# Softmax of an attention stage: exponentials of whole units after a GpSimd subtraction, or of single heads with the maximum as bias

## The chip, the cores and the metric

The kernel runs on one core of one Trainium2 chip. The metric is the device time of one execution in microseconds (us), as the median over several runs. TensorE, VectorE, ScalarE and GpSimd each work through an instruction queue of their own; SyncE issues most of the DMA transfers.

## The reference, cut to what matters

The program is a stack of two gated cross-attention blocks and two feed-forward blocks over 16 batches of 128 tokens, 512 wide. The change lies in the second attention, which has 16 heads of 32 and a causal mask:

```python
def _layernorm(x, axis=-1, eps=1e-05): ...
def _mha(q, k, v):                       # HEADS = 16, hd = 32
    scores = jnp.einsum('bhqd,bhkd->bhqk', qh, kh) / math.sqrt(hd)
    scores = jnp.where(causal[None, None], scores, jnp.asarray(MASKED_BIAS, scores.dtype))   # -10000
    attn = jax.nn.softmax(scores, axis=-1)
    out = jnp.einsum('bhqk,bhkd->bhqd', attn, vh)
...
x = x + jnp.tanh(g_xattn[0]) * _L0_xattn_ref(_layernorm(x), ctx_2048, ctx_2048)
x = x + jnp.tanh(g_ffn[0])   * _L0_ffn_ref(_layernorm(x), ...)      # silu(z w1) * (z w2), then w3
x = x + jnp.tanh(g_xattn[1]) * _L1_xattn_ref(_layernorm(x), ctx_2048, ctx_2048)
x = x + jnp.tanh(g_ffn[1])   * _L1_ffn_ref(_layernorm(x), ...)      # 8 experts, best 2, and a shared one
```

The queries are the normalised tokens, the keys and the values are the context. So for every batch, head and query the softmax needs a row maximum over 128 keys, 128 exponentials and their sum.

## The kernel before

The first part of the program (weights, first attention) ends at about 514 us and is not touched. The rest, `tokens_block`, works through four groups of four batches. In group g it interleaves two things: the attention of group g, and the first feed-forward block of group g+1 (groups 0 to 2 have it; the last group, 3, has none to interleave). After its attention each group goes through routing, a shared expert and a scatter of its rows; after the last group all rows are worked through by expert.

The attention of a group is cut into 16 units. A unit is one batch and four of its heads, so its scores are a tile of 128 queries by 4 heads by 128 keys, 128x512 numbers. Every engine has its order of work written out by hand, and waits on counting semaphores.

- **TensorE** computes the scores of four units at once (`scores`, L1664: 32 matmuls, one PSUM bank per unit), in step 2 of every four, before that step's own work. For unit u it turns the probabilities (`unit_turned`, L1679: four transposes into the one bank `pT_ps`), and multiplies the turned probabilities of the unit before with the values (`unit_mixed`, L1692). After four units `back` (L1702) turns the batch's result back, through `pT_ps` too. Between the units it runs the feed-forward products `first_a` (before the step) and `first_b` (after the first step) of a block k; there are 11 blocks (`F0`) for 16 units, and `units_of(k)` gives block k one or two units: (0,1), (2), (3,4), (5), (6,7), (8), (9,10), (11), (12,13), (14), (15). `first_a` of block k+1 waits for the VectorE instruction `silu` (L1319) of block k.
- **VectorE** in step i masks unit i+2 (`masked`, L1341: scale, and the minimum with a causal cap), takes its row maxima (`maximum`, L1348), copies the turned probabilities of unit i out of PSUM if i is even (`copy_probs`, L1359), and sums the probabilities of unit i (`denominators`, L1353). Then come layer-norm pieces (`third_stats` L899, `ln3.normal` L914), the feed-forward's `silu` and `hidden` (L1319, L1325), and after every batch `attended` (L1363 to L1374), which divides by the sums.
- **GpSimd** subtracts the maximum from the masked scores in place (`shift`, L1244), two units ahead. Between these lie the low halves of the feed-forward's hidden rows (`lo`, L1239), `add_attended` (L1249), the layer norm's `rsqrt` (L909, L910), and in group 2 the issue of the expert weights (L1219), three DMAs per block.
- **ScalarE** takes the exponentials of unit i+1 in step i (`probs`, L1913: one ACTIVATE of 128x512), copies the turned probabilities of unit i if i is odd (`copy_probs`, L1919), and `copy_mixed` (L1923) moves a batch's product out of PSUM. Ahead of the step come `first_tanh` (L1892) and `first_hi` (L1896) of the block. In group 0 it also issues eight DMAs that blank the sorted rows (`blank_rows`, L1903). The exponentials of unit 0 wait for the group before to have scattered its rows, as they share a buffer, and an activation-table load stands ahead of them.

The masked scores have three buffers, the maxima two, the probabilities two, and `pT_ps` one.

Of the kernel before, what the change touches and what calls it, by code (L numbers as in the profile page):

```python
# [25 lines left out]
P = 128  # L26
# [974 lines left out]
def tokens_block(nc, T, dram, first, rows):  # L1001
# [21 lines left out]
    with ExitStack() as ctx:  # L1023
# [47 lines left out]
        for g in (1, 2, 3):  # L1071
# [49 lines left out]
                 "a_done b_done tanh_done silu_done h_done hi_done lo_done out_done ffn0_done "  # L1121
                 "s_done s_used m_done shifted p_done den_done pt_done pt_copied pt_copied_act mixed o_done ot_copied back_done attn_done "
                 "logits_done sig_done picked weighed ranked placed row_done scattered "
# [78 lines left out]
        def _(pool):  # L1202
            caps = Chain(pool, T["pool_links"])
            caps.link(pool.memset(cap[:, :], UNMASKED))
            caps.link(pool.affine_select(out=cap[:, :], in_=cap[:, :], compare_op=ALU.is_ge, fill=MASKED,
                                      base=0, pattern=[[-1, P]], channel_multiplier=1))
# [33 lines left out]

            def shift(g, u):
                pool.wait_ge(s["m_done"], g * UNITS + u + 1)
                m = sm[u % 3]
                pool.tensor_tensor(m[:, :, :], m[:, :, :], top[u % 2][:, :].unsqueeze(2).to_broadcast([P, 4, P]),  # L1244
                                   ALU.subtract).then_inc(s["shifted"], 1)

            def add_attended(g, b):
# [14 lines left out]
            for g in range(GROUPS):  # L1262
                ffn = g + 1 < GROUPS
                for u in range(2):
                    shift(g, u)
                for c in range(F0):
                    for n, i in enumerate(units_of(c)):
                        if i + 2 < UNITS:
                            shift(g, i + 2)
                        if n == 0 and c > 0 and ffn:  # L1270
                            lo(g + 1, c - 1)
                    if g == GROUPS - 2 and c < E:
                        if c == 0:
                            pool.wait_ge(s["t1_done"], (GROUPS - 1) * TT)
                        expert_weights(c)
                    if c in (4, 7):
                        add_attended(g, (c - 4) // 3)
                    if c == F0 - 1 and ffn:
                        lo(g + 1, c)
                    if c in (6, 8, 10):  # L1280
                        ln3.rsqrt(pool, g, c // 2 - 3)
                ln3.rsqrt(pool, g, 3)
                if ffn:
                    for t in range(TT):
                        ln2.rsqrt(pool, g + 1, t)
                if g == 1:
                    first.divide(pool, 3)
                for t in range(TT):
                    z_rest(g, t)
                if g == 1:  # L1290
                    for t in range(TT):
                        first.norm.rsqrt(pool, 3, t)
                for i in range(2 * TT):
                    scatter(g, i)
# [9 lines left out]
        def _(dve):  # L1304
# [31 lines left out]

            def masked(g, u):
                dve.wait_ge(s["s_done"], g * TT + u // 4 + 1)
                if u >= 3:
                    dve.wait_ge(s["p_done"], g * UNITS + u - 2)  # L1340
                dve.scalar_tensor_tensor(out=sm[u % 3][:, :, :], in0=s_ps[u % 4][:, :].rearrange("p (j k) -> p j k", j=4), scalar=SCALE,  # L1341
                                         in1=cap[:, :].unsqueeze(1).to_broadcast([P, 4, P]),
                                         op0=ALU.mult, op1=ALU.min).then_inc(s["s_used"], 1)

            def maximum(g, u):
                dve.wait_ge(s["s_used"], g * UNITS + u + 1)
                wait(dve, s["p_done"], g * UNITS + u - 1)
                dve.tensor_reduce(top[u % 2][:, :], sm[u % 3][:, :, :], AX, ALU.max).then_inc(s["m_done"], 1)  # L1348

            def denominators(g, u):  # L1350
                b, j = divmod(u, 4)
                dve.wait_ge(s["p_done"], g * UNITS + u + 1)
                dve.tensor_reduce(den[:, b, 4 * j:4 * j + 4], pr[u % 2][:, :, :], AX, ALU.add).then_inc(s["den_done"], 1)  # L1353

# [6 lines left out]
            def attended(g, b):  # L1361
                dve.wait_ge(s["den_done"], g * UNITS + (4 * b + 4))
                c.link(dve.reciprocal(rden[:, b % 2, :], den[:, b, :]))  # L1363
# [17 lines left out]
            def step(g, i):  # L1381
# [3 lines left out]
                if i % 2 == 0:  # L1385
                    copy_probs(g, i)
                denominators(g, i)
                b, k = divmod(i, 4)
# [487 lines left out]
        def _(act):  # L1876
# [29 lines left out]
            def probs(g, u):  # L1906
                if u == 0 and g > 0:

                    act.wait_ge(s["scattered"], 16 * 2 * TT * g)
                act.wait_ge(s["shifted"], g * UNITS + u + 1)  # L1910
                wait(act, s["pt_done"], g * UNITS + u - 1)
                wait(act, s["den_done"], g * UNITS + u - 1)
                act.activation(pr[u % 2][:, :, :], sm[u % 3][:, :, :], ACT.Exp).then_inc(s["p_done"], 1)  # L1913

# [155 lines left out]
```

## Time and profile before

| | |
|---|---|
| time, median of 3 runs | 1184.43 us (1183.9 to 1185.59) |
| the profiled execution's own time | 1182.64 us |
| its span, first to last instruction | 1180.8 us |
| mean granted TensorE clock | 0.915 of full speed |
| busy: TensorE, VectorE, ScalarE, GpSimd | 991.0, 858.0, 630.5, 532.4 us |

The profile is one execution recorded on the chip. Its views are: busy time in chosen stretches, with the granted TensorE clock as a share of full speed; groups of instructions by line with their count, sum and mean duration; waits, as idle time of an engine and the instruction that ended it; the chain of waits that ended last; and the instructions in order of time. Line numbers are those of the kernel before. "Idle before" in square brackets is the time that the engine stood still ahead of the instruction, and the arrow names what released it.

### The profile page before, as it was taken

What the parts mean: (1) busy time and instruction counts of PE and PEld (TensorE: products, weight loads), DVE (VectorE), ACT (ScalarE), POOL (GpSimd) and SP (SyncE); (2) the same over time, 40 slices, a digit from 0 to 9 for tenths busy, and PEclk for the clock granted to TensorE, in tenths of its full rate; (3) what the DMA queues carried; (4) which work ended last, traced back from release to release, by engine and by line L of the source; (5) the groups of instructions that cost most, each with busy time, mean ns of one, the idle gap of its engine ahead of it and who ended that gap; (6) DMA issues with size and microseconds to landing.
All of it is one profiled execution on the core that took longest, in us unless ns stands there. A gap on an engine that the chain in (4) does not pass through costs nothing. (4 is left out here: it accounts for less than half of the span.)

```text
span 1180.8 us, 20262 instructions
## 1 busy us (share of the span) xinstructions
PE 991.0 (84%) x7310; PEld 449.3 (38%) x7340; DVE 858.0 (73%) x1325; ACT 630.5 (53%) x1069; POOL 532.4 (45%) x744
## 2 busy tenths in 40 slices
PE   6698869999999997886687599899888996697993
PEld 3244512222222221242243245444444454453551
DVE  8989779999999996744575464697688746854553
ACT  6699638889888886931022134442443343252440
POOL 5600426767675653114523233454477534433550
PEclk9899959999999998999798898999899987668996
DMA  5030043545444346149049970711039502003437
GB/s 183 10 99 1 27 143 101 165 130 162 137 138 157 111 141 145 51 108 183 6 99 217 210 158 13 168 38 36 1 83 151 90 5 85 1 14 98 133 114 284
DMA packets 110440, 123.88 MB, mean 105 GB/s; under 512 B 17651, under 2 KB 85382, under 8 KB 110342
## 3 DMA queue, kind: packets, MB, share of 16 engines
q1 hardware_dynamic: 72230, 69.44, 21.5%
q0 software_dynamic: 20576, 35.18, 11.5%
q10 hardware_dynamic: 17536, 17.97, 7.9%
q8 instruction: 60, 0.98, 0.4%
q14 instruction: 38, 0.31, 0.1%
HBM read 75.57 MB, written 54.05 MB: 110 GB/s over the span
## 5 line engine op out<-in xcount | busy, mean ns | idle before, releaser
L737 DVE TENSOR_REDUCE maxima<-score_ps 128x2 f32<-128x1024 f32 x256 | 298.2, 1221 | 35.0 <-PE score_ps L775 34.5
L853 ACT ACTIVATE exp<-score_t_ps 128x512 f32<-128x512 f32 x512 | 278.4, 598 | 55.5 <-PE score_t_ps L793 44.9
L818 PE MATMUL mix_ps<-exp,weights_then_stacks 128*32 128x256 f32 x2048 | 173.6, 412 | 10.9 <-ACT mixed L867 10.9
L1244 POOL TENSOR_TENSOR masked<-masked,max 128x512 f32<-128x512 f32 x64 | 66.7, 1042 | 110.8 <-DVE max L1348 110.7
L1892 ACT ACTIVATE silu<-bank 128x512 f32<-128x512 f32 x44 | 26.2, 597 | 168.7 <-PE bank L1628 124.4
L775 PE MATMUL score_ps<-weights_then_stacks 48*128 48x512 f16 x512 | 102.3, 395 | 14.7 <-DMA weights_then_stacks<-pieces_dram 6.9
L793 PE MATMUL score_t_ps<-weights_then_stacks 49*128 49x512 f16 x512 | 101.7, 393 | 6.6 <-DMA weights_then_stacks<-maxima_rows 3.4
L818 PEld LDWEIGHTS mix_ps<-exp,weights_then_stacks 128*32 128x32 f32 x2048 | 56.9, 149 | 108.7 <-issue 51.7
L399 PE MATMUL nf_acc<-w_step,w_diag 128*128 128x512 bf16 (+1 forms) x264 | 59.3, 377 | 15.4 <-POOL w_diag L270 9.8
L1653 PE MATMUL bank<-w3T,tile_rows 128*128 128x512 bf16 x248 | 69.8, 379 | 0.7 <-issue 0.5
L1679 PE MATMUL bank<-ident,probs 128*128 128x128 f32 x256 | 46.6, 312 | 28.1 <-ACT probs L1913 18.5
L1628 PE MATMUL bank<-z_t_hi,w1T 128*128 128x512 f16 x132 | 54.2, 410 | 16.6 <-DVE silu L1319 15.2
L793 PEld LDWEIGHTS score_t_ps<-weights_then_stacks 49*128 49x128 f16 x512 | 25.5, 93 | 109.3 <-ACT exp L853 78.9
L1913 ACT ACTIVATE probs<-masked 128x512 f32<-128x512 f32 x64 | 39.8, 626 | 41.0 <-DVE den L1353 23.3
L399 PE MATMUL nf_acc<-experts,w_diag 128*128 128x512 bf16 (+1 forms) x264 | 58.1, 373 | 4.2 <-DVE experts L317 3.9
L1298 POOL DMA_INDIRECT results_dram<-w2T,goes_to x39 | 38.4, 985 | 49.3 <-ACT w2T L1984 42.6
L1341 DVE SCALAR_TENSOR_TENSOR masked<-bank,causal_cap 128x512 f32<-128x512 f32 x64 | 43.7, 683 | 22.8 <-PE bank L1664 22.8
L909 POOL TENSOR_TENSOR ln_tmp<-ln_mean_variance,ln_const 128x1 f32<-128x1 f32 x48 | 10.5, 218 | 104.8 <-DVE ln_mean_variance L903 104.6
L446 ACT ACTIVATE experts<-weights_then_stacks,w_turns 128x1408 bf16<-128x1408 bf16 x36 | 49.9, 1457 | 9.7 <-DVE weights_then_stacks L309 9.7
L1319 DVE SCALAR_TENSOR_TENSOR silu<-silu,bank 128x512 f32<-128x512 f32 x44 | 29.8, 677 | 34.3 <-ACT silu L1892 34.3
L1628 PE MATMUL bank<-z_t_lo,w1T 128*128 128x512 f16 x132 | 53.9, 408 | 0.0
L446 ACT ACTIVATE w_step<-weights_then_stacks,w_turns 128x1408 bf16<-128x1408 bf16 x36 | 49.8, 1456 | 5.7 <-DVE weights_then_stacks L309 5.7
(247 smaller groups left out, 2055.1 us busy)
## 6 DMA issues: line engine op xcount, KB each, us to landing
sorted_dram<-zeros ACTq DMA_DIRECT2D x8, 2193.0 KB, 32.0
weights_then_stacks<-pieces_dram SPq DMA_DIRECT2D x128, 96.0 KB, 2.3
mix_dram<-mixed SPq DMA_DIRECT2D x32, 256.0 KB, 2.4
pieces_dram<-tile_rows POOLq DMA_DIRECT2D x28, 256.0 KB, 2.8
experts<-in_e_w POOLq DMA_DIRECT2D x24, 256.0 KB, 5.4
w1T<-sorted_dram SPq DMA_DIRECT2D x39, 129.0 KB, 2.2
weights_then_stacks<-in_ctx_v SPq DMA_DIRECT2D x16, 256.0 KB, 3.5
v_ctx<-in_ctx SPq DMA_DIRECT2D x4, 1024.0 KB, 5.6
```

The costliest lines, as they stand in the source:

```text
L399: ins = pe.matmul(acc[i % 2][:, a:a + w], diag[:, j, :], step[i % 2][:, j, a:a + w], start=(n == 0), stop=(n == STEPS - 1))
L446: act.activation(step[i % 2][:, MORE + j, :], wn[:, columns(i)], ACT.Sign, bias=turns[:, j:j + 1]).then_inc(signs_ready, 1)
L737: dve.tensor_reduce(both, sps[s % 2][:, :, :], AX, ALU.max).then_inc(s_used, 1)
L775: ins = pe.matmul(sps[s % 2][:, a, :], qs[g % 4][rows, hh, t * P:(t + 1) * P], ks[g % 4][rows, hh, :], start=True, stop=True)
L793: pe.matmul(stp[use_t(g, s, a) % BANKS][:, :], ks[g % 4][rows, hh, t * P:(t + 1) * P], qs[g % 4][rows, hh, :], start=True, stop=True).then ...
L818: ins = pe.matmul(mix_ps[32 * j:32 * j + 2 * R, cols], vt[b % 2][:, t, :, 4 * (g % 2) + j], ex[2 * t + j % 2][:, j // 2, cols], start=(r = ...
L853: act.activation(ex[s][:, a, :], stp[u % BANKS][:, :], ACT.Exp, scale=0.25).then_inc(st_used, 1)
L1244: pool.tensor_tensor(m[:, :, :], m[:, :, :], top[u % 2][:, :].unsqueeze(2).to_broadcast([P, 4, P]), ALU.subtract).then_inc(s["shifted"], 1)
L1341: dve.scalar_tensor_tensor(out=sm[u % 3][:, :, :], in0=s_ps[u % 4][:, :].rearrange("p (j k) -> p j k", j=4), scalar=SCALE, in1=cap[:, :].u ...
L1628: ins = pe.matmul(out[:, :], T[w][:, c, k * P:(k + 1) * P], z[:, c, :], start=(c == 0 and i == 0), stop=(c == CT - 1 and i == 1))
L1653: ins = pe.matmul(out_ps[t][:, :], p[:, t * P:(t + 1) * P], T["w3T"][:, f, :], start=(f == 0 and p is hidden_hi[0]), stop=(f == F0 - 1 and ...
L1679: ins = pe.transpose(pT_ps[:, j * P:(j + 1) * P], pr[u % 2][:, j, :], T["ident32"][:, :])
```

## The change

The exponentials are taken per head, by four ACTIVATEs of 128x128 in place of one of 128x512. Each has the head's row maximum as its bias, one number per partition, and gives the head's sum through ScalarE's accumulator. So the subtraction on GpSimd and the sums on VectorE go. The sign of the masked scores is turned round (the cap is negated, minimum becomes maximum, and the maximum becomes a minimum) since the bias is added: exp(-m + min m). The semaphores of the two removed steps go with them; `attended` waits for the exponentials of its batch.

```diff
             for g in range(GROUPS):
                 ffn = g + 1 < GROUPS
-                for u in range(2):
-                    shift(g, u)
                 for c in range(F0):
-                    for n, i in enumerate(units_of(c)):
-                        if i + 2 < UNITS:
-                            shift(g, i + 2)
-                        if n == 0 and c > 0 and ffn:
-                            lo(g + 1, c - 1)
+                    if c > 0 and ffn:
+                        lo(g + 1, c - 1)
...
-                dve.scalar_tensor_tensor(out=sm[u % 3][:, :, :], in0=s_ps[u % 4][:, :].rearrange("p (j k) -> p j k", j=4), scalar=SCALE,
+                dve.scalar_tensor_tensor(out=sm[u % 3][:, :, :], in0=s_ps[u % 4][:, :].rearrange("p (j k) -> p j k", j=4), scalar=-SCALE,
                                          in1=cap[:, :].unsqueeze(1).to_broadcast([P, 4, P]),
-                                         op0=ALU.mult, op1=ALU.min).then_inc(s["s_used"], 1)
+                                         op0=ALU.mult, op1=ALU.max).then_inc(s["s_used"], 1)
...
-                dve.tensor_reduce(top[u % 2][:, :], sm[u % 3][:, :, :], AX, ALU.max).then_inc(s["m_done"], 1)
-
-            def denominators(g, u):
-                b, j = divmod(u, 4)
-                dve.wait_ge(s["p_done"], g * UNITS + u + 1)
-                dve.tensor_reduce(den[:, b, 4 * j:4 * j + 4], pr[u % 2][:, :, :], AX, ALU.add).then_inc(s["den_done"], 1)
+                dve.tensor_reduce(top[u % 2][:, :], sm[u % 3][:, :, :], AX, ALU.min).then_inc(s["m_done"], 1)
...
-                dve.wait_ge(s["den_done"], g * UNITS + (4 * b + 4))
+                dve.wait_ge(s["p_done"], g * UNITS + (4 * b + 4))
...
-                denominators(g, i)
...
-                act.wait_ge(s["shifted"], g * UNITS + u + 1)
+                act.wait_ge(s["m_done"], g * UNITS + u + 1)
                 wait(act, s["pt_done"], g * UNITS + u - 1)
-                wait(act, s["den_done"], g * UNITS + u - 1)
-                act.activation(pr[u % 2][:, :, :], sm[u % 3][:, :, :], ACT.Exp).then_inc(s["p_done"], 1)
+                b, j = divmod(u, 4)
+                for k in range(4):
+                    ins = act.activation(pr[u % 2][:, k, :], sm[u % 3][:, k, :], ACT.Exp, bias=top[u % 2][:, k:k + 1], scale=-1.0,
+                                         accum_out=den[:, b, 4 * j + k:4 * j + k + 1])
+                ins.then_inc(s["p_done"], 1)
```

## Rows read from the trace of the kernel before

**Rows 1.** Busy time of the four attention stages; columns: stretch, length, engines, TensorE clock, DMA.

```profile
605.00:700.00 95.00, 70.26 (x485) 34.25 (x486) 55.37 (x92) 27.19 (x50) 33.09 (x33) 0.86 1.05 202
750.00:815.00 65.00, 60.60 (x478) 31.05 (x480) 53.05 (x89) 28.23 (x51) 31.83 (x32) 0.97 0.33 64
868.00:938.00 70.00, 61.06 (x488) 31.03 (x487) 57.03 (x93) 28.80 (x51) 51.03 (x58) 1.00 0.76 113
984.00:1036.00 52.00, 33.83 (x331) 21.46 (x326) 42.71 (x74) 17.66 (x29) 21.34 (x24) 0.63 0.10 31
```

**Rows 2.** TensorE's instructions after idle time in group 1's attention, by time.

```profile
762.65 0.39 PE L1628 MATMUL bank<-z_t_hi,w1T 128*128 128x512 f16 x1 [0.54 <-DVE silu L1319]
...
785.80 0.39 PE L1628 MATMUL bank<-z_t_hi,w1T 128*128 128x512 f16 x1 [1.06 <-DVE silu L1319]
...
797.84 0.39 PE L1628 MATMUL bank<-z_t_hi,w1T 128*128 128x512 f16 x1 [0.65 <-DVE silu L1319]
```

**Rows 3.** The same in group 2's attention.

```profile
872.38 0.66 PE L1679 MATMUL bank<-ident,probs 128*128 128x128 f32 x4 [2.81 <-ACT probs L1913]
881.81 0.39 PE L1628 MATMUL bank<-z_t_hi,w1T 128*128 128x512 f16 x1 [0.55 <-DVE silu L1319]
...
906.55 0.39 PE L1628 MATMUL bank<-z_t_hi,w1T 128*128 128x512 f16 x1 [2.65 <-DVE silu L1319]
...
920.34 0.39 PE L1628 MATMUL bank<-z_t_hi,w1T 128*128 128x512 f16 x1 [2.17 <-DVE silu L1319]
```

**Rows 4.** VectorE's waits in group 2: sum in us, times, longest.

```profile
DVE ln_stats L899 <- POOL x_state L1249: 1.7, 2, 1.5
...
DVE z L914 <- POOL ln_rstd L910: 1.1, 1, 1.1
```

**Rows 5.** Groups of instructions by line, 600 to 1040 us: busy us, mean ns, idle before.

```profile
L1353 DVE TENSOR_REDUCE den<-probs 128x4 f32<-128x512 f32 x64 | 43.2, 676 | 0.0
...
L1913 ACT ACTIVATE probs<-masked 128x512 f32<-128x512 f32 x64 | 39.8, 626 | 41.0 <-DVE den L1353 23.3 <-POOL masked L1244 17.6
...
L1959 ACT ACTIVATE probs<-z,route_weight 128x512 bf16<-128x512 f32 x24 | 15.3, 709 | 1.0 <-DVE probs L1468 1.0
```

**Rows 6.** ScalarE's lines with a pointer bias (L446) and of few columns (L1962); ns min/median/max.

```profile
L446 ACT ACTIVATE w_step<-weights_then_stacks,w_turns x36: 1451/1454/1469, 9.4 to 123.1; 128x1408 bf16<-128x1408 bf16 x36
...
L1962 ACT ACTIVATE route_score<-bank x4: 198/198/198, 723.5 to 1048.6; 128x32 f32<-128x32 f32 x4
```

**Rows 7.** Units 3 and 4 of group 1, by time: exponentials, copy, transposes.

```profile
765.60 0.62 ACT L1913 ACTIVATE probs<-masked 128x512 f32<-128x512 f32 x1
766.12 0.59 ACT L1919 ACTIVATE probs<-bank 128x512 f32<-128x512 f32 x1
...
767.01 0.60 PE L1679 MATMUL bank<-ident,probs 128*128 128x128 f32 x4
```

**Rows 8.** The start of group 2's attention, by time.

```profile
869.30 1.04 POOL L1244 TENSOR_TENSOR masked<-masked,max 128x512 f32<-128x512 f32 x1 [0.86 <-DVE max L1348]
...
870.40 1.28 ACT L1913 ACT_TABLE_LOAD   x1 [3.90 <-issue]
```

**Rows 9.** The score matmuls of group 3's third and fourth batch, by time.

```profile
1004.65 2.09 PE L1664 MATMUL bank<-k_t,z_t 32*128 32x128 f32 x32
...
1017.33 2.09 PE L1664 MATMUL bank<-k_t,z_t 32*128 32x128 f32 x32
```

**Rows 10.** The chain of waits that ended last, end of group 3's attention: start, length, work.

```profile
1032.66 1.10 PE bank L1679 x4
...
1034.43 0.70 PE bank L1692 x8
1035.15 0.61 ACT z L1923
1035.81 1.13 PE bank L1702 x4
1037.03 0.70 DVE z L1367
```

More of the change, by code:

```diff
@@ L1121, in tokens_block @@
                  "a_done b_done tanh_done silu_done h_done hi_done lo_done out_done ffn0_done "
-                 "s_done s_used m_done shifted p_done den_done pt_done pt_copied pt_copied_act mixed o_done ot_copied back_done attn_done "
+                 "s_done s_used m_done p_done pt_done pt_copied pt_copied_act mixed o_done ot_copied back_done attn_done "
                  "logits_done sig_done picked weighed ranked placed row_done scattered "
@@ L1203, in _ @@
             caps = Chain(pool, T["pool_links"])
-            caps.link(pool.memset(cap[:, :], UNMASKED))
-            caps.link(pool.affine_select(out=cap[:, :], in_=cap[:, :], compare_op=ALU.is_ge, fill=MASKED,
+            caps.link(pool.memset(cap[:, :], -UNMASKED))
+            caps.link(pool.affine_select(out=cap[:, :], in_=cap[:, :], compare_op=ALU.is_ge, fill=-MASKED,
                                       base=0, pattern=[[-1, P]], channel_multiplier=1))
@@ L1239, in lo @@
                 pool.tensor_tensor(hidden_lo[c], hf[c % 2][:, :], hidden_hi[c], ALU.subtract).then_inc(s["lo_done"], 1)
[L1241 to L1245, printed above, removed]
             def add_attended(g, b):
```

## Prediction

> **What bounds the kernel now.** The change touches only the four attention stages, so I read the busy times of these four stretches first [rows 1]. The reader is to see three kinds of stage. In groups 1 and 2 TensorE is busy for 60.6 of 65 and 61.1 of 70 us at nearly full clock: it sets the pace, and only its gaps can be won. In group 0 the DMA engines are full (share 1.05) and TensorE is busy for 70 of 95: ScalarE is held while it issues the blanking DMAs, and the rest waits for ScalarE. In group 3, without feed-forward work, TensorE idles for a third at a clock of 0.63, and VectorE is the fullest, 42.7 of 52 us. ScalarE is never above 44%.
>
> Next come TensorE's gaps in groups 1 and 2, in order of time [rows 2, 3]. Most are one wait: `first_a` of the next block stands until VectorE has done `silu`. In step i VectorE issues mask, maximum, copy and the sums of unit i ahead of `silu`, so one sum lies in each of these gaps. Group 2's two long gaps hold a second wait: VectorE itself stands 1.5 and 1.1 us for `add_attended` and `rsqrt` on GpSimd [rows 4], which queue there behind subtractions and expert DMAs.
>
> Then the groups by line [rows 5]: 64 sums of 0.676 us on VectorE, 64 exponentials of 0.626 on ScalarE, which wait 23.3 us behind sums and 17.6 behind subtractions.
>
> **What goes.** 16 sums per group, 10.8 us of VectorE, and 16 subtractions of 1.04 us of GpSimd [rows 8]. Per gap the sum is worth the smaller of gap and 0.68 us. Group 1: 0.54 + 0.68 + 0.65 = 1.9. Group 2: 0.55, then 2.65 less at most 0.68 + 1.5, and 2.17 less at most 0.68 + 1.1, as GpSimd's queue no longer holds the subtractions that wait for late maxima: 0.55 + 2.2 + 1.8 = 4.5. In group 0 the gaps belong to ScalarE's issue; I count nothing, the blanking DMAs cover it.
>
> **What an exponential costs now.** No row has an ACTIVATE of 128 columns with a pointer operand, or an accumulator read. Two pointer-operand rows give a slope: 1454 ns at 1408 columns and 709 at 512 [rows 5, 6], 0.83 ns a column, so 128 columns take 0.39 us, of which 0.28 is fixed. The next ACTIVATE starts 0.10 before the one ahead ends (765.60 + 0.62 against 766.12 [rows 7]), so heads without the read follow each other every 0.29: 1.16 a unit. The read lies between nothing and a whole fixed part, 0.28 a head, which makes 2.29 a unit. I take the nearest row, the ACTIVATE of few columns, 0.198 long and so 0.10 of the queue [rows 6]: 0.39 a head, **1.56 us a unit** where one exponential held 0.52, and 1.66 until the probabilities are done where it was 0.63. ScalarE gains 16 x 1.04 = 17 us a group, to about 45 of 65 us: not the fullest.
>
> The Trainium skill speaks against splitting (ScalarE: Activation LUTs, What ACT_TABLE_LOAD costs): an ACTIVATE with a pointer bias has 280 ns of fixed cost whatever its length. The rows' 0.28 agrees; by its figures the four would take 4 x 387 - 3 x 93 = 1.27 us without reads, about 0.1 more than by the rows.
>
> **The latency of a unit** hardly moves: from maximum to finished exponentials it was subtraction, hand-over and exponential (1.04 + 0.1 + 0.63 = 1.8), and it is 0.06 + 1.66 = 1.7. What is late next is what stands behind the exponentials in ScalarE's queue: the copy of odd units. In a block with two units TensorE has only `first_b` between their transposes, and the second transposes need both the second unit's exponentials and the first's copy. In block (3,4) the exponentials start at 765.60, the copy 1.56 later, ending after 0.59 and 0.05 of hand-over at 767.80; TensorE was there at 767.01 [rows 7]: 0.8 lost. In (12,13) the first unit's copy is VectorE's, and only the exponentials count: 765.60 + 1.66 + 0.05 in the same position, 0.3 lost. In (6,7) and (9,10) the score matmuls stand in between (2.09 us at the lower clock [rows 9], half that here), which covers it; blocks of one unit have a whole `first_a`. So 1.1 per group in 1 and 2, and 0.3 in group 0, whose last blocks come after the blanking.
>
> **Starts.** The first exponentials wait for maximum, scatter and table load (1.28). Without the subtraction the load can start 1.13 earlier, and the exponentials end 1.03 later: nothing. But in group 2 the scatter may not be done: it had landed by 870.40 at the latest [rows 8]. If only then, 1.0 is lost; I take the middle, 0.5.
>
> **Group 3.** VectorE loses 4 x 0.68 of the 12.68 us from one score block to the next [rows 9], but ScalarE's queue takes the pace. Walked from the end of the third batch's scores, with durations of [rows 5, 7, 9, 10] (mask and maximum 0.7 each): unit 8's exponentials 1.5 to 3.2, copy of unit 7 to 3.8, transposes to 4.9, mixing to 5.55, `copy_mixed` to 6.2, `back` to 7.3, division to 8.05, unit 9's transposes to 9.1, mixing to 9.8, next scores to 11.9: 0.8 won. The batch before is held by exponentials and copy of unit 5 and 6 and wins nothing; the last one, to its division, takes 16.3 where it was 1037.03 - 1019.42 = 17.6: 1.3 won. Total 2.0.
>
> **The sum**: group 0 +0.3; group 1 -1.9 + 1.1 = -0.8; group 2 -4.5 + 1.1 + 0.5 = -2.9; group 3 -2.0: **-5.4 us**, on the profiled execution's 1182.64 some 1177.2. That execution is 1.8 below the median; against the median the forecast is **1179.0 us**.
>
> Bounds. Read free: 0.4 instead of 1.1 in the pairs, starts 0.5 shorter in three groups, group 3 a further 0.9: about -10, 1174.4. Read at 0.28: stalls 1.5 + 1.0 + 0.5 (now (9,10) too) in groups 1 and 2, 1.0 in group 0, starts 0.65 later, scatter late, group 3 +3.4: 1.0 + 1.8 + 0.2 + 3.4 = +6.4, 1190.8.
>
> **Rivals.**
> - *ScalarE becomes the bound (slower).* The accumulator read stands in line with its full fixed part; place: the copies behind the exponentials in blocks (3,4) and (9,10), and group 3's chain. 1190.8 at a unit of 2.29; between -5.4 at 1.56 and +6.4 at 2.29 it turns at about 1.9 us a unit. For it: no row prices the read. Against: ACTIVATEs overlap [rows 7]. Chance 0.17.
> - *The gaps stay (same).* Another wait ends just after the sum: the next mask waits for scores, `hidden` for its product, and GpSimd's `add_attended` for its own DMAs. With half of the 6.4 us of gaps: -2.2, and with group 3 at nothing -0.2: 1184.2. Against: no second wait is seen behind 0.65 or 1.06 [rows 2]. Chance 0.22.
> - *Group 0 pays (slower).* If the blanking queue runs dry between issues, ScalarE's extra 1.04 over units 3 to 11, nine times, comes on top: 9.4 - 5.4 = +4, 1188.4. Against: DMA share 1.05 throughout [rows 1]. Chance 0.05.
> - *The clock (little won).* TensorE's idle time at group 2's start grows from 2.81 [rows 3] to some 3.3 us or more; the stage ran at 1.00 [rows 1]. If it falls to 1.2 GHz there, the transposes take 1.10 [rows 10] for 0.66, 0.4 lost, and that ratio over the next 3 us of products is some 1.8 more (an estimate): 2.2 lost, 1181.2. Group 3 shows such a fall (0.63). The Trainium skill (TensorE: Matmul & The Clock Gate, Part 1: The HAM clock gate) says that the half rate is the default and activity releases it. Chance 0.06.
>
> The forecast itself holds 0.50, from about 1176 to 1182.
>
> **How the numbers follow.** A measurement tells 0.2%, 2.4 us, from no change. Faster: the forecast's 0.50 and the clock's 0.04 = 0.54. Same: 0.22, the rest of the clock 0.02 and the turn of the first rival 0.03 = 0.27. Slower: 0.14 + 0.05 = 0.19. The range reaches from the cheap end to most of the dear one: 1174.5 to 1189.5.
>
> **What would show it.** Right: exponentials of about 0.39 with reads of about 0.2 behind them, a unit of 1.5 to 1.7 us from first to last; no idle time of TensorE before `first_a` in group 1, under 0.6 in group 2; a new wait of 0.8 for the copy L1919 in block (3,4); group 0's last blanking issue ending where it did; group 3's score blocks some 11.9 apart. Wrong: units above 1.9 us, TensorE waiting for exponentials in most blocks, or gaps before `first_a` of the old size.

## The result: 7 to 11.5 us won where 5.4 were forecast, and the profile after

Medians of four runs each on one chip: 1172.78 us (1171.9 to 1174.36) after, 1184.24 us (1183.9 to 1185.59) before, ratio 0.9903, 95% interval 0.9885 to 0.992. Two further sets of the same kernel gave 0.9926 (0.9898 to 0.9955) and 0.9939 (0.9912 to 0.9965), so the gain lies between 7 and 11.5 us. The forecast of 1179.0 was too high and its range (1174.5 to 1189.5) did not hold the time. The profiled execution took 1171.9 us (span 1170.1, granted clock 0.922).

One execution is not enough to say where the time went: untouched parts of this program differ by some us between executions of one kernel. So the stages are taken from two profiles of the kernel before (the one shown, and run g1) and three of the kernel after (the one shown, and runs e1 and h1). A stage of group g runs from its first score matmul (group 0), or from the first matmul of the shared expert's output of the group before, to that matmul of its own group; group 3's ends with the first transposes of the third layer norm behind the attention.

| stage | before, two profiles | after, three profiles | difference of means | forecast |
|---|---|---|---|---|
| to the first scores | 600.7, 606.4 | 604.7, 601.7, 604.5 | +0.1 | 0 |
| group 0 | 135.2, 133.2 | 129.3, 132.2, 129.6 | -3.8 | +0.3 |
| group 1 | 120.7, 120.5 | 120.3, 120.6, 119.6 | -0.5 | -0.8 |
| group 2 | 118.0, 118.0 | 115.3, 117.3, 115.0 | -2.1 | -2.9 |
| group 3 | 63.2, 62.9 | 59.0, 59.1, 58.9 | -4.0 | -2.0 |
| rest | 143.1, 142.8 | 141.5, 142.4, 142.3 | -0.9 | 0 |

Groups 1 and 2 came out near the forecast. Group 3 won twice what it was given, in every profile. Group 0 was given a small loss and won.

The four attention stages in the profile after, busy time by engine as in [rows 1] (TensorE, its weight loads, VectorE, ScalarE, GpSimd; the last three numbers are TensorE's clock, the DMA share and GB/s):

```profile
605.00:700.00 95.00, 72.15 (x525) 35.59 (x519) 49.72 (x82) 42.84 (x162) 16.62 (x17) 0.87 1.04 204
745.00:810.00 65.00, 60.05 (x481) 30.80 (x479) 46.37 (x77) 43.17 (x161) 15.50 (x16) 0.97 0.34 67
860.00:932.00 72.00, 64.79 (x537) 34.42 (x537) 50.22 (x84) 47.24 (x169) 37.95 (x45) 0.98 0.75 114
978.00:1030.00 52.00, 33.70 (x343) 22.20 (x344) 34.98 (x62) 33.48 (x144) 4.73 (x8) 0.69 0.10 31
```

VectorE and GpSimd are emptier, ScalarE goes from 28.2 to 43.2 us of group 1's 65: not the fullest, as forecast. The new exponentials by line (duration min/median/max in ns):

```profile
L1898 ACT ACTIVATE probs<-masked,max x256: 384/389/403, 609.3 to 1020.4; 128x128 f32<-128x128 f32 x128
L1898 ACT ACTIVATION_READ_ACCUMULATOR probs<-masked,max x256: 185/189/198, 609.7 to 1020.7; 128x1 f32 x128
```

The estimate was 0.39 and 0.198 us. The queue shows what a unit holds, in block (3,4) of group 1 from the copy of unit 3 to the copy of the mixed rows (start, length, by time):

```profile
764.26 0.58 ACT L1906 ACTIVATE probs<-bank 128x512 f32<-128x512 f32 x1
764.74 0.39 ACT L1898 ACTIVATE probs<-masked,max 128x128 f32<-128x128 f32 x1
765.03 0.19 ACT L1898 ACTIVATION_READ_ACCUMULATOR probs<-masked,max 128x1 f32 x1
765.12 0.39 ACT L1898 ACTIVATE probs<-masked,max 128x128 f32<-128x128 f32 x1
...
766.28 0.58 ACT L1910 ACTIVATE z<-bank 128x512 f32<-128x512 f32 x1
```

Heads follow each other every 0.385 us, a unit holds the queue for 766.28 - 764.74 = 1.54 us (forecast 1.56). TensorE's instructions after idle time in group 1, by time, where [rows 2] stood:

```profile
749.59 1.12 PE L1663 MATMUL bank<-ident,probs 128*128 128x128 f32 x4 [2.71 <-ACT probs L1898]
...
764.98 0.63 PE L1663 MATMUL bank<-ident,probs 128*128 128x128 f32 x4 [0.69 <-ACT probs L1906]
...
771.11 0.63 PE L1686 MATMUL bank<-ident,z 128*128 128x128 f32 x4 [0.69 <-ACT probs L1906]
...
783.18 0.66 PE L1686 MATMUL bank<-ident,z 128*128 128x128 f32 x4 [0.59 <-ACT z L1910]
```

The three gaps ahead of `first_a` are gone. In their place TensorE waits 0.69 us for the copy of unit 3, as forecast (0.8), and twice more, which was not: the turning back of a batch (L1686) waits for the copy of its last odd unit and for the copy of mixed rows, which stand behind longer exponentials too. Group 2 has the same three (887.08, 893.21, 905.29), and none of its gaps ahead of `first_a`. Its start, ScalarE and then TensorE (the first fence in order of time, the second busy time from the first transposes to the second scores):

```profile
866.93 1.28 ACT L1898 ACT_TABLE_LOAD   x1 [2.77 <-issue]
869.64 0.40 ACT L1898 ACTIVATE probs<-masked,max 128x128 f32<-128x128 f32 x1 [1.44 <-DMA sorted_dram<-probs,route_place_number]
```

```profile
871.34:877.97 6.63, 6.63 (x33) 3.00 (x33) 3.95 (x6) 4.10 (x18) 0.00 (x0) 0.74 0.45 67
```

and the same stretch of the kernel before, which is not among its rows:

```profile
872.38:877.32 4.94, 4.94 (x33) 2.52 (x33) 4.76 (x8) 2.18 (x4) 1.22 (x2) 1.00 0.00 0
```

The exponentials stand 1.44 us for the scatter, TensorE idles for 4.13 us where it was 2.81 [rows 3], and then its granted clock is 0.74 instead of 1.00: the same 33 matmuls take 6.63 us for 4.94. The scores of the second batch come 3.0 us later, 2.7 to 3.4 us over the three profiles after (13.4 to 14.1 us from the first for 10.8). The rest of the loop, 58.1 us before, takes 54.1.

### The profile page after: what moved, and what is told of

It is laid out like the page before. It is cut to its first block and busy times, and to the rows that moved or that the text cites. A ratio compares the mean times of both kernels' runs of the same rounds, so it can differ in the third digit from the quotient of the medians.

```text
span 1170.1 us, 20579 instructions
## 1 busy us (share of the span) xinstructions
PE 986.6 (84%) x7310; PEld 446.3 (38%) x7340; DVE 819.3 (70%) x1261; ACT 692.5 (59%) x1517; POOL 465.2 (40%) x680
## 5 line engine op out<-in xcount | busy, mean ns | idle before, releaser
L818 PE MATMUL mix_ps<-exp,weights_then_stacks 128*32 128x256 f32 x2048 | 173.6, 412 | 10.7 <-ACT mixed L867 10.7
L775 PE MATMUL score_ps<-weights_then_stacks 48*128 48x512 f16 x512 | 102.4, 396 | 17.7 <-DMA weights_then_stacks<-pieces_dram 10.0
L1898 ACT ACTIVATE probs<-masked,max 128x128 f32<-128x128 f32 x256 | 98.9, 390 | 13.1 <-DVE max L1338 11.6
L1239 POOL TENSOR_TENSOR tile_rows<-hidden,tile_rows 128x512 f16<-128x512 f32 x20 | 23.1, 1155 | 119.7 <-ACT tile_rows L1880 119.7
L909 POOL TENSOR_TENSOR ln_tmp<-ln_mean_variance,ln_const 128x1 f32<-128x1 f32 x48 | 10.4, 216 | 134.6 <-DVE ln_mean_variance L903 134.4
L1308 DVE SCALAR_TENSOR_TENSOR silu<-silu,bank 128x512 f32<-128x512 f32 x44 | 29.9, 680 | 37.6 <-ACT silu L1876 37.5
L446 ACT ACTIVATE experts<-weights_then_stacks,w_turns 128x1408 bf16<-128x1408 bf16 x36 | 49.9, 1456 | 8.2 <-DVE weights_then_stacks L309 8.2
L446 ACT ACTIVATE w_step<-weights_then_stacks,w_turns 128x1408 bf16<-128x1408 bf16 x36 | 49.8, 1456 | 6.7 <-DVE weights_then_stacks L309 6.7
```

What stands on the lines that cost most here:

```text
L446: act.activation(step[i % 2][:, MORE + j, :], wn[:, columns(i)], ACT.Sign, bias=turns[:, j:j + 1]).then_inc(signs_ready, 1)
L775: ins = pe.matmul(sps[s % 2][:, a, :], qs[g % 4][rows, hh, t * P:(t + 1) * P], ks[g % 4][rows, hh, :], start=True, stop=True)
L818: ins = pe.matmul(mix_ps[32 * j:32 * j + 2 * R, cols], vt[b % 2][:, t, :, 4 * (g % 2) + j], ex[2 * t + j % 2][:, j // 2, cols], start=(r = ...
L1898: ins = act.activation(pr[u % 2][:, k, :], sm[u % 3][:, k, :], ACT.Exp, bias=top[u % 2][:, k:k + 1], scale=-1.0, accum_out=den[:, b, 4 * j ...
```

## The experiments

Ratios are to the kernel before, run on the same chip in the same set, with 95% intervals.

**e1, the change again**, beside e2 to e4.

> The changed kernel once more, unaltered. Theory A (the change itself brings all of the 11.5 us): again 1171.5 to 1174.5 us, and group 0, from its first score matmul to group 1's, again 139 us. Rival (part of it is chance of one execution: the clock's phase in the router stages, the transfers of the first part): the stages that the change doesn't touch differ from the first profile of the changed kernel by some us, the first part by up to 4 us, and group 0 takes 141 to 145 us.

Measured: 1174.3 us for 1183.9, 0.9926 (0.9898 to 0.9955). Group 0, from its first scores to group 1's, took 142.1 us where the first profile has 139.2, as the rival had it.

**e2, the accumulator only.** The sums go to four plain exponentials; the subtraction stays on GpSimd.

```diff
-                act.activation(pr[u % 2][:, :, :], sm[u % 3][:, :, :], ACT.Exp).then_inc(s["p_done"], 1)
+                for k in range(4):
+                    ins = act.activation(pr[u % 2][:, k, :], sm[u % 3][:, k, :], ACT.Exp,
+                                         accum_out=den[:, b, 4 * j + k:4 * j + k + 1])
```

> One half of the change: four exponentials per unit with the sums from the accumulator, no sums on VectorE; the subtraction stays on GpSimd and there is no bias. Theory V (the gain comes from VectorE's queue): most of it is here, 1175 to 1179 us, no idle time of TensorE before the feed-forward products. Theory G (it comes from the subtraction's latency and GpSimd's queue): subtraction and longer exponentials now lie behind each other, 1.1 us more per unit, so 1183 to 1189 us.

Measured: 1183.08 us, 1.0 (0.9979 to 1.0022): nothing, as theory G had it.

**e3, the bias only.** Four exponentials with the bias; the sums stay on VectorE.

```diff
-                    ins = act.activation(..., bias=top[u % 2][:, k:k + 1], scale=-1.0, accum_out=den[...])
+                    ins = act.activation(..., bias=top[u % 2][:, k:k + 1], scale=-1.0)
...
+                dve.tensor_reduce(den[:, b, 4 * j:4 * j + 4], pr[u % 2][:, :, :], AX, ALU.add).then_inc(s["den_done"], 1)
```

> The other half: four exponentials per unit with the maximum as bias, no subtraction on GpSimd; the sums stay on VectorE, no accumulator. Theory V: VectorE's queue is as full as before and waits for later exponentials, 1183 to 1188 us, the idle time before the feed-forward products back at 2 to 5 us per group. Theory G: most of the gain is here, 1174 to 1178 us.

Measured: 1180.89 us, 0.9981 (0.9953 to 1.0009), between the two theories. Neither half is worth what the whole is.

**e4, both removals without ScalarE's price.** One exponential per unit; subtraction and sums are left out (the denominators are 1).

```diff
+            c.link(dve.memset(den[:, :, :], 1.0))
...
-                for k in range(4):
-                    ins = act.activation(..., bias=top[u % 2][:, k:k + 1], scale=-1.0, accum_out=den[...])
+                act.activation(pr[u % 2][:, :, :], sm[u % 3][:, :, :], ACT.Exp).then_inc(s["p_done"], 1)
```

> Leaves out the subtraction and the sums altogether (the exponentials are of the unshifted scores, and the sums are taken as one); one exponential of 128x512 per unit as before. It has what the change takes away and not what it adds. If ScalarE's four exponentials cost what the stalls in the changed kernel's profile add up to (0.7 + 0.7 + 0.6 in groups 1 and 2, some 3 at group 2's start, 1 to 2 in group 3): 1163 to 1168 us. If ScalarE's work is hidden: 1171 to 1173 us, as the changed kernel.

Measured: 1157.76 us, 0.9789 (0.9753 to 0.9825), under both expectations. So the change wins 25 us by what it removes and gives 16 back on ScalarE. TensorE's instructions after idle time in e4's group 1, by time, show where the price is paid:

```profile
747.49 0.66 PE L1663 MATMUL bank<-ident,probs 128*128 128x128 f32 x4 [1.69 <-ACT probs L1896]
...
763.64 0.63 PE L1663 MATMUL bank<-ident,probs 128*128 128x128 f32 x4 [0.17 <-DVE probs L1344]
```

The start idles 1.69 us where the change has 2.71, the 1.02 us of the longer first unit, and the three stalls behind ScalarE's queue are not there. Those are 2.8 of the 4.2 us by which group 1 is longer in the change's first profile. Another 1.3 lie between the first transposes and the second scores, 6.3 us at a granted clock of 0.78 for 4.9 at 1.00 in e4; but h1 has 1.00 there too.

**f1, f2: one removal each, without ScalarE's price.** f1 is the kernel before with the sums left out (denominators 1). f2 takes one maximum over the four heads as the bias of one exponential of 512 columns; its sums stay.

```diff
-                dve.tensor_reduce(top[u % 2][:, :], sm[u % 3][:, :, :], AX, ALU.min)
+                dve.tensor_reduce(top[u % 2][:, 0:1], sm[u % 3][:, :, :].rearrange("p j k -> p (j k)"), AX, ALU.min)
...
+                act.activation(pr[u % 2][:, :, :], sm[u % 3][:, :, :], ACT.Exp, bias=top[u % 2][:, 0:1],
+                               scale=-1.0).then_inc(s["p_done"], 1)
```

> The kernel before with VectorE's sums left out (the denominators are set to 1); the subtraction on GpSimd and the one exponential per unit stay. Two theories of why neither half of the change won anything alone. Additive: each removal has its own worth and ScalarE's longer unit its own price, and they add. The four kernels so far (before 1183.9, sums from the accumulator only 1183.1, bias only 1180.9, both removals without ScalarE's price 1157.8, the change 1174.3) then give: price of four exponentials with reads 16.5 us, without reads 5.8, worth of the sums 17.3, of the subtraction 8.8; so this kernel takes 1183.9 - 17.3 = 1166.6 us. Overlap: subtraction and sum lie in one chain of a unit behind which the next thing always waits, so taking one away uncovers the other; this kernel then wins little, 1178 to 1182 us, and most of e4's gain of 26 us needs both.

> The subtraction is gone but the exponential is not split: one maximum over the four heads of a unit for each query, used as the bias of one ACTIVATE of 512 columns; the sums stay on VectorE. Additive: worth of the subtraction 8.8 us, less 64 x 0.08 us of a longer ACTIVATE (the pointer-operand row of 512 columns was 709 ns, the plain one 626), so 1175 to 1177 us. Overlap: 1180 to 1184, no better than the bias alone with four exponentials (1180.9). If splitting into four ACTIVATEs has a price of 5.8 us, this kernel is about that much below 1180.9 too.

Measured: f1 0.9932 (0.991 to 0.9954), f2 0.9947 (0.9924 to 0.9969): 8.0 and 6.3 us of 1184, together 14, where both at once are worth 25 (e4). By the medians neither theory had the size (f2's interval reaches both): the removals do not add up, and either alone is worth more than the overlap allowed. Group 2's waits ahead of `first_a` show the overlap. In f1:

```profile
908.02 0.39 PE L1623 MATMUL bank<-z_t_hi,w1T 128*128 128x512 f16 x1 [2.29 <-DVE silu L1320]
...
922.79 0.39 PE L1623 MATMUL bank<-z_t_hi,w1T 128*128 128x512 f16 x1 [2.17 <-DVE silu L1320]
```

and in f2:

```profile
889.03 0.39 PE L1618 MATMUL bank<-z_t_hi,w1T 128*128 128x512 f16 x1 [0.55 <-DVE silu L1308]
...
912.18 0.39 PE L1618 MATMUL bank<-z_t_hi,w1T 128*128 128x512 f16 x1 [1.06 <-DVE silu L1308]
...
924.27 0.39 PE L1618 MATMUL bank<-z_t_hi,w1T 128*128 128x512 f16 x1 [0.69 <-DVE silu L1308]
```

Without the sums the two long gaps keep 2.29 and 2.17 us of their 2.65 and 2.17 [rows 3], since VectorE still waits for GpSimd (2.68 us for `add_attended`, 2.25 for `rsqrt`); without the subtraction they shrink to 1.06 and 0.69, the size of group 1's; only both removals close them. That is the prediction's reading of these gaps as a sum and a wait for GpSimd.

**f3, f4: the parts of ScalarE's price.** f3 is the change without the reads (denominators 1); f4 the kernel before with its exponential split in four plain ones.

```diff
-                                         accum_out=den[:, b, 4 * j + k:4 * j + k + 1])
```

```diff
-                act.activation(pr[u % 2][:, :, :], sm[u % 3][:, :, :], ACT.Exp).then_inc(s["p_done"], 1)
+                for k in range(4):
+                    ins = act.activation(pr[u % 2][:, k, :], sm[u % 3][:, k, :], ACT.Exp)
+                ins.then_inc(s["p_done"], 1)
```

> The changed kernel without the accumulator reads (denominators set to 1, sums left out), so that a unit's four exponentials should hold ScalarE's queue for about 1.16 us instead of 1.54. Additive: the reads' price is 16.5 - 5.8 = 10.7 us, so 1163.6. Price by the queue alone: a unit is 0.38 us shorter of the 1.03 us that the change added, and the change lies 16.5 us above the kernel without ScalarE's price, so 0.37 of it, 6.1 us: 1168.2. If the price is a threshold in ScalarE's queue, it falls by more than that share.

> The kernel before with only its exponential split into four plain ACTIVATEs of 128 columns; subtraction and sums stay. Additive: 5.8 us dearer than before, 1189.7. If the price of a longer unit is hidden as long as the sums on VectorE follow each unit anyway, no change: 1183 to 1185. If four ACTIVATEs without a pointer operand follow each other faster than 0.29 us, the price is smaller still.

Measured: f3 0.9883 (0.986 to 0.9905), f4 1.0011 (0.9992 to 1.003). The split alone costs nothing that can be told while sums and subtraction are there. f3 came out at the share of the queue (1168.2 of 1183.9 is 0.9867), not at the additive 0.983. Four exponentials without reads, on ScalarE, and the two waits of TensorE that answer to the change's 0.69 us:

```profile
771.91 1.27 ACT L1899 ACTIVATE probs<-masked,max 128x128 f32<-128x128 f32 x4
```

```profile
772.16 0.63 PE L1664 MATMUL bank<-ident,probs 128*128 128x128 f32 x4 [0.31 <-ACT probs L1906]
...
777.91 0.63 PE L1687 MATMUL bank<-ident,z 128*128 128x128 f32 x4 [0.31 <-ACT probs L1906]
```

Four of 0.39 us end after 1.27, so they follow each other every 0.29; with the reads it was 0.385, so a read holds the queue for 0.09 us. Each stall is 0.38 us shorter, four reads.

**g1, the kernel before again.**

> The kernel before once more, for a second profile of it. If group 0's 5.9 us and the first part's 4.0 us between the first two profiles were chance, this profile differs from the first by 1 to 4 us there, with the first blanking issue again 5.8 us after the first scores; the time is that of before within 0.2%. If they belong to the change, this profile repeats the first one's group 0 (135 us from first scores to the shared expert's first output) within 1 us, on a chip where the blanking takes as long.

Measured: 0.9987 (0.9964 to 1.0009). Its profile is the second number of each pair before in the table: the first scores 5.7 us later, group 0 2.1 us shorter, groups 1 to 3 within 0.3. So chance is in the first part and in group 0.

**g3, g4: blanking early.** The eight blanking DMAs are issued in ScalarE's first feed-forward loop, in the change (g3) and in the kernel before (g4).

```diff
             for k in range(F0):
                 first_tanh(0, k)
                 if k > 0:
                     first_hi(0, k - 1)
+                if k < 8:
+                    blank_rows(k)
...
-                    if g == 0 and k < 8:
-                        blank_rows(k)
```

> The changed kernel with its eight blanking issues moved from group 0's attention ahead to the first feed-forward loop of ScalarE. Theory: group 0's attention is paced by the blanking's transfers (first issue to end of last 70.2 to 72.2 us on one chip, 78.1 on the other), not by exponentials. Then its loop falls from some 92 us to group 1's 66, and the first feed-forward loop gets longer by what ScalarE's held issues cost there, up to 25 us; in all 0 to 15 us under the change. If group 0 is paced by something else, its loop stays near 90.

> The same move of the blanking issues in the kernel before. Theory: with the blanking out of group 0, the change is worth there what it is worth in group 1, under 1 us; the pair with the blanking early then differs by group 1 and 2 twice over and group 3: 0.5 + 0.5 + 1.7 + 4.1 = 6 to 7 us. Rival: the change wins in group 0 by relieving VectorE and GpSimd under the blanking; then the pair differs by 3 us less than the original pair does.

Measured: g3 1187.59 us, 1.0047 (1.0021 to 1.0073), g4 1196.81, 1.0114 (1.0089 to 1.0139). Both are slower: the first scores come at 642.5 us, 38 later, and group 0 gives back less. But the question is answered. Group 0's loop in the change, with the blanking and, in g3, without it (busy time by engine, clock, DMA share):

```profile
604.66:696.46 91.80, 68.95 (x508) 34.28 (x510) 49.84 (x83) 41.73 (x160) 15.46 (x16) 0.87 1.05 206
```

```profile
642.50:709.57 67.07, 61.53 (x508) 31.74 (x510) 49.43 (x83) 41.89 (x160) 15.47 (x16) 0.97 0.06 17
```

The loop is 24.7 us shorter with the same work: the transfers set it. Without them the change wins 0.8 us there (67.07 for 67.88 in g4), like group 1. The pair still differs by 9.2 us, more than the theory or the rival had.

**h1, h2: the change a third time, and the copies of odd units on VectorE** (h2; g2 is the same kernel in another set).

```diff
-                dve.tensor_copy(prT[0][:, :, :], ...).then_inc(s["pt_copied"], 1)
+                dve.tensor_copy(prT[u % 2][:, :, :], ...).then_inc(s["pt_copied_act" if u % 2 else "pt_copied"], 1)
...
-                if i % 2 == 0:
-                    copy_probs(g, i)
+                copy_probs(g, i)
```

> The changed kernel with the copies of odd units moved from ScalarE to VectorE, which the sums left 10.8 us emptier per group. Theory: the change's new stalls of TensorE in groups 1 and 2 (0.69 for the transposes in block (3,4), 0.69 for the transposes back in block (6,7)) come from the copy that stands behind 1.54 us of exponentials in ScalarE's queue; they go, 1.4 us a group, and the stall of 0.59 behind the copy of mixed rows stays. In group 3 the same copy is off the exponentials' queue, 1 us. Sum 3 to 5 us under the change. Rival: VectorE's copy stands behind mask and maximum of the unit after next (1.4 us) and comes no earlier; then the stalls have VectorE's name and the time is the change's within 2 us, or VectorE, the fullest in group 3, makes that stage 1 to 2 us longer.

> The changed kernel a third time, beside the two below on one chip. If the gain is made of the start of the blanking (1.1 us), the end of group 0's loop (1.2), groups 1 to 3 (0.4 + 2.0 + 4.2) and 1 to 2 us in stages that the change doesn't touch, the time is 9 to 11 us under before, and the third batch of scores in group 3 again lasts 10.3 to 10.7 us at a granted clock above 0.8, where before has 12.7 at 0.63. If that clock was chance, the batch takes 11.5 us or more in this profile.

> The changed kernel with the copies of odd units on VectorE, again, beside the change on one chip: it was 0.9917 of before where the change was 0.9926, too little to tell. By its profile two stalls of 0.69 us are gone from groups 1 and 2 and the stall behind the copy of mixed rows is 0.28 where it was 0.59, so 1.7 us a group, 3.4 in all, and group 3 lost about 1: 2 to 3 us under the change. If what a stall gave back went into later waits, it is the change's time within 1 us.

Measured: g2 0.9917 (0.9891 to 0.9944); h1 0.9939 (0.9912 to 0.9965), h2 0.9911 (0.9882 to 0.994). h1 is 7.6 us under before by the medians, less than the 9 to 11 expected; its third batch of scores in group 3 took 10.43 us at a clock of 0.83, as expected. g2 is 1 us ahead of e1 by their ratios, less than the 3 to 5 expected. In h2's group 1 one stall of the three is left:

```profile
782.35 0.66 PE L1685 MATMUL bank<-ident,z 128*128 128x128 f32 x4 [0.29 <-ACT z L1909]
```

Groups 1 and 2 are 1.1 and 0.7 us shorter than in h1 (118.5 and 114.3), but group 3's attention is 2.1 longer (51.9 for 49.9): there VectorE is the fuller one. By the medians it is 2.3 us ahead of h1, less than the two intervals can tell apart.

**h3, a version that asks little of ScalarE.** f2 (its one exponential per unit takes 0.72 us where that of before takes 0.63), with the two halves of the 128 columns added on GpSimd and the 64 that are left summed on VectorE.

```diff
+                pool.tensor_tensor(fold[u % 2][:, :, :], pr[u % 2][:, :, 0:P // 2], pr[u % 2][:, :, P // 2:P],
+                                   ALU.add).then_inc(s["folded"], 1)
...
-                dve.tensor_reduce(den[:, b, 4 * j:4 * j + 4], pr[u % 2][:, :, :], AX, ALU.add).then_inc(s["den_done"], 1)
+                dve.tensor_reduce(den[:, b, 4 * j:4 * j + 4], fold[u % 2][:, :, :], AX, ALU.add).then_inc(s["den_done"], 1)
```

> One maximum for the four heads of a unit as the bias of one ACTIVATE, and half of the sums' work on GpSimd, which the subtraction left: it adds the two halves of the 128 columns, VectorE sums the 64 that are left, some 0.36 us for 0.68. ScalarE pays nothing. The two gaps that the sums hold (0.55, 1.06, 0.7 in groups 1 and 2 with the sums whole) shrink by 0.32 each, 0.9 us a group, and group 3 by half of the 3.6 us between the one maximum with sums (52.8 us) and the change without (49.2 to 50): 3.5 us under the kernel with one maximum, which was 0.9947 of before: 0.992, level with the change. If VectorE then waits for GpSimd's halves, it is no better than 0.9947.

Measured: 1169.74 us, 0.9901 (0.9862 to 0.994), beside 0.9939 of the change: a little ahead by the medians, and level within the intervals. VectorE's sums take 410 ns for 676, GpSimd's additions 729:

```profile
L1245 POOL TENSOR_TENSOR fold<-probs 128x256 f32<-128x256 f32 x64 | 46.5, 729 | 44.2 <-ACT probs L1912 34.3 <-DVE den L1352 9.8
```

```profile
L1352 DVE TENSOR_REDUCE den<-fold 128x4 f32<-128x256 f32 x64 | 26.2, 410 | 2.7 <-POOL fold L1245 2.7
```

## Why the prediction was wrong

By the stages the change won 11.2 us, 5.8 more than forecast: 4.1 of them in group 0, 2.0 in group 3 and 0.9 behind it, while groups 1 and 2 together won 1.1 less.

**Group 3 is a step that failed: "ScalarE's queue takes the pace", and the 11.9 us walked along it.** That was to be the time from the third score block to the fourth, 0.8 less than the 12.68 of [rows 9]. Busy time and clock of that batch, kernel by kernel; first those that keep the sums on VectorE: before, f4, f2.

```profile
1004.65:1017.33 12.68, 8.62 (x86) 5.66 (x85) 11.04 (x20) 3.97 (x7) 4.67 (x6) 0.63 0.00 1
```

```profile
1012.12:1024.80 12.68, 9.79 (x86) 6.18 (x85) 11.01 (x19) 4.96 (x19) 4.66 (x5) 0.50 0.00 0
```

```profile
1007.52:1020.20 12.68, 7.92 (x86) 5.21 (x85) 11.01 (x19) 3.88 (x7) 1.26 (x1) 0.77 0.00 0
```

12.68 us at a clock of 0.63, 0.50 and 0.77, with and without the subtraction, with one exponential and with four: neither TensorE's clock nor ScalarE sets this batch. VectorE does, with 11.0 us of work. Between the division of the batch ahead and the end of this one it stands for the new scores, and never more than 0.15 us besides. So it is before, and so after the change, where it has four sums less to do (one holds its queue for 0.59 us):

```profile
1006.81 0.69 DVE L1341 SCALAR_TENSOR_TENSOR masked<-bank,causal_cap 128x512 f32<-128x512 f32 x1 [1.29 <-PE bank L1664]
```

```profile
1000.74 0.69 DVE L1331 SCALAR_TENSOR_TENSOR masked<-bank,causal_cap 128x512 f32<-128x512 f32 x1 [1.29 <-PE bank L1648]
```

The same batch in the change, h1 and e4:

```profile
998.58:1009.26 10.68, 7.36 (x86) 4.86 (x85) 8.88 (x16) 6.80 (x31) 1.26 (x1) 0.82 0.00 0
```

```profile
998.21:1008.64 10.43, 7.24 (x85) 4.87 (x85) 8.64 (x15) 6.87 (x32) 1.26 (x1) 0.83 0.00 0
```

```profile
989.32:999.53 10.21, 7.23 (x85) 4.86 (x85) 8.53 (x15) 3.21 (x6) 1.26 (x1) 0.80 0.00 0
```

With both removals it takes 10.3 to 10.7 us (e1: 10.33), and with one exponential per unit still 10.21: ScalarE's price there is 0.1 to 0.5 us. TensorE's last waits in the change do name ScalarE (0.94 us for exponentials, 0.99 for the copy of mixed rows), where e4's name VectorE, so the path of the walk exists; its length was wrong. The walk took its transposes and products from the low clock (1.10 and 0.70 us [rows 10]); here the clock is 0.82 and they mostly take 0.63 and 0.43. With the measured durations the walk is 1.5 to 1.9 us shorter, 10.0 to 10.4 (an estimate): ScalarE's queue is level with VectorE's, not 1.7 us longer. That batch won 2.2 us for the 0.8 forecast; the other three won 1.8 for 1.3. The sums are what it takes: f1, with the subtraction and one exponential per unit, has 10.54 at 0.86. But e2, with the subtraction and four exponentials, has 12.64 at 0.64, so ScalarE's longer unit does show where the subtraction is still ahead of it.

**Group 0, "I count nothing", failed too: a term of 1.1 us was left out, and the rest is open.** The blanking does pace the group (g3), but its start belongs to the exponentials: ScalarE issues the first one behind those of unit 0 in its queue, so the subtraction ahead of these held it too. The first issue before, and then after:

```profile
606.49 0.42 ACTq L1903 DMA_DIRECT2D sorted_dram<-zeros  x1
```

```profile
609.38 0.42 ACTq L1887 DMA_DIRECT2D sorted_dram<-zeros  x1
```

That is 5.82 us behind the first scores (600.67) before, and 4.72 (604.66) after. In the thirteen other profiles with the blanking in place it is 5.81 to 5.83 with the subtraction and 4.69 to 4.72 without it, so 1.1 us is shown. The rest of the 3.8 is not: from the first issue to the end of the last issue the five profiles have 72.2 and 70.6 before, 70.2, 71.8 and 68.5 after, and f1 to f4 76.7 to 78.1, whatever they leave out; the logits and shared products after the loop took 39.2 and 37.5 us before, 37.5 to 37.8 after. Such differences occur within one kernel. They lean one way, though. From the first scores to the first product behind the loop it is 94.8 to 96.1 us in the three profiles with the subtraction and 91.5 to 94.4 in the eight without it; in f1 and f4 it is 102.4, in f2 and f3, without the subtraction, 101.8 and 99.6. So more than 1.1 us may belong to the change, and no run tells how much. The rival in which group 0 pays falls.

**Group 1, near the forecast by two misses.** All of its gaps went, 2.25 us for the 1.9 counted, so the rival in which they stay falls. The stall of 0.8 in block (3,4) was 0.69; the 0.3 in (12,13) did not come, and two stalls at the turning back (0.69, 0.59) were overlooked, since the walk followed only the units' own transposes: 2.0 us for 1.1.

**Group 2, right in sum by misses that cancel.** The loop behind the second scores won 4.1 us for 3.4 forecast: its gaps went whole, 5.4 us for 4.5, against the same stalls. The start cost 3.0 us, not 0.5: the rival with the clock, given 0.06, came true inside a forecast that was otherwise kept. It was priced at 2.2 on top of the late scatter; the runs show 1.3 of longer idle time and 6.63 - 4.94 = 1.7 of lower clock. The Trainium skill (TensorE: Matmul & The Clock Gate, Part 1: The HAM clock gate) has the half rate as the default, and activity releases it. The 0.74 behind 4.13 us of idle time, a mean over the levels of 1.2 and 2.4 GHz, fits that. But that the longer idle time lowered the clock is not shown: the kernel before has 1.00 behind 2.81 us here, and in group 1 of the same profile 0.75 behind 2.82, from the first transposes to the second scores:

```profile
751.62:758.16 6.54, 6.54 (x33) 3.23 (x33) 5.05 (x8) 2.18 (x4) 1.47 (x2) 0.75 1.04 194
```

In group 2 f1 has 0.74 behind 2.81 us, and e4 1.00 behind 3.36. The feed-forward's last products, the logits and the shared products behind the loop, 39.2 us before, took 37.5, 39.4 and 37.5, which makes up the rest; by chance, as f1, with the subtraction, has 37.5 too.

**The costs on ScalarE** were as estimated: 0.39 us a head, 0.09 of queue for a read, 1.54 a unit. The rival in which a read holds a whole fixed part, 0.28, and the kernel gets slower, falls. Without reads four take 1.27 us from first start to last end (f3). That is the estimate worked out from the Trainium skill (ScalarE: Activation LUTs, What ACT_TABLE_LOAD costs). The rows give 1.16 + 0.10 = 1.26 for the same, so the 0.1 between the two that the prediction saw was the time held in the queue set against the time to the last end.

**Left open:** some 2.7 us of group 0 and 0.9 behind group 3, which no run tells from chance; why the clock is above 0.8 in group 3's third batch after; and why both removals are worth 11 us more together than apart. The profiles place about 5 of the 11: behind the second scores of group 2 the loop won 0.2 us in f1, 3.3 in f2 and 6.7 in e4, in group 1 2.4, nothing and 3.4, and group 3's attention 4.9, 1.3 and 7.1.

## What to carry to other kernels

Two pieces of work that lie in one engine's wait are costed together: either removal alone leaves the other's wait. Four exponentials without reads cost nothing beside the old waits (f4) and some 11 us once these were gone (the ratios of f3 and e4). In a stage with a varying clock a walk is made at both levels, and is held against the queue of the engine that never stands still; and a stage filled with transfers is still moved by whatever stands ahead of the first issue.

## What the runs showed of the hardware

The read of the accumulator is recorded at 0.19 us and holds ScalarE's queue for 0.09: heads of 128 columns follow each other every 0.385 us with it and every 0.29 without it. GpSimd's addition of 128x256 took 0.73 us, where its subtraction of 128x512 took 1.04 [rows 8]: half the columns, 0.7 of the time. The eight issues of the blanking, 17.5 MB, took 68 to 72 us on ScalarE from the first to the end of the last in eleven profiles, and 77 to 78 in the four of one set; in the change's first profile the third and each later one held it for 5.7 to 10.8 us. The last of the transfers landed 88 to 96 us after the first issue in the eleven, and 101 to 102 in the four. TensorE's granted clock does not follow from the length of the idle time ahead alone: behind 2.7 us in group 1 the matmuls up to the second scores ran at 0.78 in the change's first profile and at 1.00 in h1.
